# The scores of every pair one slot early, across jobs too, and the last additions on VectorE

**Profile.** One profiled execution on the slowest core, in us unless ns is written; L12 is line 12 of the kernel. 1 busy time (PEld: TensorE's weight loads), 2 busy tenths in 40 slices (PEclk: granted clock), 3 DMA queues, 4 the chain that ended last, 5 costly groups with the idle time before them and its releaser, 6 DMA issues.

```text
span 829.9 us, 19929 instructions
## 1 busy us (share of the span) xinstructions
PE 701.2 (84%) x7442; PEld 477.4 (58%) x7443; DVE 505.4 (61%) x1126; ACT 370.4 (45%) x831; POOL 277.0 (33%) x396
## 2 busy tenths in 40 slices
PE   3999999999899899999997889950479999999950
PEld 2566666665666556566564556640346766667740
DVE  4577776766676565757666485738825445444437
ACT  4455555545354445453525433442324444444424
POOL 6001020102101212313212241122667777777633
PEclk9999999999999899999999899965579999999995
DMA  4308000000000010010101001010121111111118
GB/s 109 109 22 246 16 15 25 15 24 15 14 24 15 18 45 2 27 38 23 40 15 35 5 15 40 27 51 1 60 88 48 50 49 47 47 51 48 43 60 267
DMA packets 36734, 39.15 MB, mean 47 GB/s; under 512 B 11792, under 2 KB 26960, under 8 KB 36528
## 3 DMA queue, kind: packets, MB, share of 16 engines
q1 hardware_dynamic: 32112, 28.74, 11.3%
q0 software_dynamic: 4544, 9.32, 3.8%
HBM read 20.80 MB, written 10.94 MB: 38 GB/s over the span
## 4 chain that ended last, share of the span: by engine, by line
PE 60%; DVE 17%; issue 7%; POOL 7%; ACT 5%; DMA 2%; SPq 0%; DVEq 0%; POOLq 0%; ACTq 0%
PE ps_s L663 11%; PE ring L1058 7%; PE ring L1042 7%; PE ps_s L1030 6%; PE ring L679 6%; PE ring L1008 5%; DVE rmax L1213 5%; DVE shifted L1217 5%; PE ring L671 4%; PE ring L932 3%; POOL room L595 2%; PE ring L995 2%; PE ps_s L1020 2%; PE ring L941 2%; ACT fres L1108 1%
## 5 line engine op out<-in xcount | busy, mean ns | idle before, releaser
L1213 DVE TENSOR_REDUCE rmax<-ps_s 128x16 f32<-128x1024 f32 x96 | 116.8, 1217 | 77.2 <-PE ps_s L1030 77.2
L1093 ACT ACTIVATE probsT<-ring 128x512 f32<-128x512 f32 x192 | 104.1, 591 | 132.7 <-PE ring L1042 132.6
L1058 PEld LDWEIGHTS ring<-vbd,probsT 128*64 128x64 f32 x3072 | 99.6, 140 | 53.6 <-issue 35.7
L1217 DVE TENSOR_TENSOR shifted<-ps_s,rmax 128x1024 f32<-128x1024 f32 x96 | 117.6, 1225 | 9.9
L1058 PE MATMUL ring<-vbd,probsT 128*64 128x18 f32 x3072 | 108.6, 214 | 4.6 <-DVE att L1228 2.0
L1042 PE MATMUL ring<-const,shifted 128*128 128x128 f32 x768 | 108.6, 286 | 0.0
L663 PE MATMUL ps_s<-w_exp,room 128*128 x284 | 106.6, 499 | 0.6 <-ACT room L713 0.6
L1030 PE MATMUL ps_s<-room,qT 64*64 64x512 f32 x768 | 100.6, 604 | 0.0
L746 DVE SCALAR_TENSOR_TENSOR room<-room,ps_s 128x384 f32<-128x384 f32 x71 | 39.3, 554 | 99.9 <-ACT room L719 99.9
L1042 PEld LDWEIGHTS ring<-const,shifted 128*128 128x128 f32 x768 | 85.4, 144 | 3.4 <-issue 0.5
L616 POOL DMA_INDIRECT y_dram<-room,scatter_rows x71 | 69.9, 984 | 44.0 <-DVE room L755 42.8
(11 more groups left out here) (176 smaller groups left out, 958.2 us busy)
## 6 DMA issues: line engine op xcount, KB each, us to landing
room<-kS SPq DMA_DIRECT2D x192, 32.0 KB, 1.9
room<-y_dram SPq DMA_DIRECT2D x16, 256.0 KB, 6.2
room<-in_x SPq DMA_DIRECT2D x8, 256.0 KB, 3.7
hn_dram<-hn SPq DMA_DIRECT2D x8, 256.0 KB, 2.3
base_dram<-base SPq DMA_DIRECT2D x8, 256.0 KB, 2.4
room<-base_dram SPq DMA_DIRECT2D x1, 2048.0 KB, 8.0
out<-room SPq DMA_DIRECT2D x8, 256.0 KB, 3.6
cin<-in_ctx SPq DMA_DIRECT2D x8, 192.0 KB, 3.1
```

The costliest lines, as they stand in the source:

```text
L1058: last = mm(ring[u.bank][rows, c:c + 2 * (D + 1)], probsT[p % 2][:, k, rows], vbd[r][:, at:at + 2 * (D + 1)], start=True, stop=True)
L1093: nc.scalar.activation(probsT[p % 2][:, 4 * g:4 * g + 4, :], ring[u.bank][:].rearrange("p (k c) -> p k c", c=P), ACT.Exp, scale=SCALE)\
L1213: V.reduce_max(rmax[p % 2][:], ps_s[p % 2][:], AX.X).then_inc(rmax_ready, 1)
L1217: V.tensor_tensor(shifted[p % 2][:], ps_s[p % 2][:], rmax[p % 2][:].unsqueeze(2).broadcast_to([P, HEADS, SEQ]), ALU.subtract)\
```

**Old kernel.**

| what | value |
|---|---|
| median of 3 runs | 831.12 us (828.6 to 832.57) |
| profiled execution, its own time | 831.9 us |
| its span, first to last instruction | 829.9 us |
| mean granted TensorE clock | 0.928 of full speed |
| busy PE, DVE, ACT, POOL | 84%, 61%, 45%, 33% of the span |
| chain that ended last | PE 60%, DVE 17%, issue 7%, POOL 7%, ACT 5%, DMA 2% |

**Reference program.**

```python
x = x + self_attn(layernorm(x))            # 16 heads of 8, causal
x = x + cross_attn(layernorm(x), ctx_768)  # q from x, k and v from ctx, then relu MLP 128-256-128
x = x + ffn(layernorm(x))                  # h = z + attention(rmsnorm(z)), causal, with rotary q and k
                                           # y = h + moe(rmsnorm(h)): 8 experts of 384, top 2
```

**Patch.** In `walk` the scores and the shift of the following pair are now issued ahead in every slot, also in a job's last one, where the following pair is the first of the next job. Before, the last slot issued the next job's first scores behind its transposes, and the next slot began with the second pair's scores. At the end of the program all eight joining additions are on VectorE, and `combine_pool` is gone.

```diff
     for n in range(N_JOBS):
         for p in range(SUB):
-            if p < SUB - 1:
-                scores(n, p + 1)
+            following = (n, p + 1) if p < SUB - 1 else (n + 1, 0)
+            if following[0] < N_JOBS:
+                scores(*following)
             steps(steps_at(n, p, 0))
-            if p < SUB - 1:
-                shift(n, p + 1)
+            if following[0] < N_JOBS:
+                shift(*following)
             if p > 0:
                 attend(n, p - 1)
             elif n > 0:
                 attend(n - 1, SUB - 1)
             exps(n, p)
-            if p == SUB - 1 and n + 1 < N_JOBS:
-                scores(n + 1, 0)
-                shift(n + 1, 0)
             steps(steps_at(n, p, 1))
...
         for t in range(TILES):
-            if t in POOL_SUMS:
-                sp.wait_ge(summed_pool, POOL_SUMS.index(t) + 1)
-            else:
-                sp.wait_ge(summed, t + 1 - len([x for x in POOL_SUMS if x < t]))
+            sp.wait_ge(summed, t + 1)
             sp.dma_start(out_t[t], residual[:, t * SUB:(t + 1) * SUB, :]).then_inc(stored, 16)
...
-            if t in POOL_SUMS:
-                continue
             dve.wait_ge(weighed, (t + 1) * SUB)
             dve.wait_ge(first_added, (t + 1) * SUB)
             sl = slice(t * SUB, (t + 1) * SUB)
             V.tensor_tensor(residual[:, sl, :], y0[:, sl, :], y1[:, sl, :], ALU.add).then_inc(summed, 1)
-
-    def combine_pool(pool):
...
-        combine_pool(pool)
```

More of the change, by code:

```diff
@@ L409, in _build @@
     PARTS = 8
-    POOL_SUMS = (0, 1, 3, 4, 6)
     base_loaded = sem("base_loaded")
@@ L416, in _build @@
     summed = sem("summed")
-    summed_pool = sem("summed_pool")
     stored = sem("stored")
```

**Predicted.** In the attention walk only TensorE's idle time, clock and order could yield gains, with VectorE's queue late. Terms 2.8 + 0.8 + 2.5 + 2.2 - 1.1 - 1.1 + 1.1 = 7.2 us gave 824.0 us, range 818.5 to 829.5.

**Effect.** New time over old: 0.9863, so faster.

| | before | changed |
|---|---|---|
| median | 831.85 us (828.6 to 832.9, 4 runs) | 820.1 us (819.95 to 822.47, 4 runs) |
| profiled execution, its own time | 831.9 us | 819.95 us |
| its span | 829.9 us | 818.1 us |
| mean granted clock | 0.928 | 0.935 |

The ratio is 0.9863, with a 95% interval of 0.983 to 0.9897: faster by 11.4 us (8.6 to 14.1), where 7.1 were forecast. The direction was right and the time lies in the range, but near rival (b) (819 us) and just outside the band of the forecast itself (821 to 827.5).

What follows compares the result with a forecast made beforehand.

Steps and rivals of the forecast that it cites:

- rival (b): Walk: fewer, shorter waits also remove two of six clock drops, 5 us more gained, 819 us; chance 0.13.
- Fourth slot: Last slot of a job: early scores cover TensorE's waits before the attention product; gain 2.8 us, job 23's 0.84 stays.
- Early jobs: Three waits of 0.27 us before `cT`, caused by VectorE's queue behind two shifts, go; gain 0.8 us.
- Rotary successors: Jobs 10, 15, 17, 19, 21: VectorE's train comes 0.54 us earlier in four, 0.34 in job 21; gain 2.5 us.
- Late `xT` in jobs 9, 12 and 14: The chain to the late `xT` starts earlier, 0.75 us each; gain 2.2 us of waits.
- rival (a): Walk: waits only move, gains before a late `xT` return as longer waits there; 828.6 us, chance 0.21.
- Losses: Walk: splitting two pairs' scores costs 1.1 us, the late normalisation holding its ring bank longer another 1.1 us.
- Rival (c): 23 boundaries: late normalisation frees its bank 2.5 us later; slower by 0.5% from 0.54 us average wait; chance 0.05.
- Tail: End of program: five additions moved from GpSimd to VectorE cost 2.79 us instead of 3.86; gain 1.1 us.
- The clock: Walk: about 27 us at half clock, worth up to 13.6 us; counted as none lost or gained.

Runs made afterwards that it cites:

- e9: Changed kernel with VectorE's old order in the fourth slot (normalisation ahead of the next job's first shift): 819.42 us, ratio 0.9826 to the kernel before.
- e1: Changed walk with the old additions (five on GpSimd): 821.48 us, ratio 0.9875 to the kernel before.
- e2: Walk of the kernel before with the new additions, all eight on VectorE: 831.5 us, ratio 0.999 to the kernel before.
- e7: Changed kernel with the new order only at boundaries into jobs 1 to 11: 828.3 us, ratio 0.9943 to the kernel before.
- e11: Kernel before with the rotary steps `ap`, `xT`, `k` and `kr` half a slot later: 824.34 us, ratio 0.9913 to the kernel before.
- e5: Changed kernel with the rotary steps `ap`, `xT`, `k` and `kr` half a slot later: 817.96 us, ratio 0.9834 to the kernel before.
- e3: Kernel before with the fourth pair's scores computed twice in the eight jobs two ahead of a rotary one: 823.9 us, ratio 0.9919.
- e8_second_half: Changed kernel with the new order only at boundaries into jobs 12 to 23: 824.12 us, ratio 0.9886 to the kernel before.
- e6_shift_first: Changed kernel with the second pair's shift ahead of `q`'s rope product on VectorE: 820.04 us, ratio 0.9827 to the kernel before.
- e4_fill_after: Changed kernel with the fourth pair's scores computed twice in the eight jobs two ahead of a rotary one: 819.74 us, ratio 0.9842 to the kernel before.
- e10_late_xT_old_dve: Changed kernel with rotary steps half a slot later and VectorE's old fourth-slot order: 808.36 us, ratio 0.971 to the kernel before.

**Why the prediction was right, and what it missed.**

**Fourth slot, 2.8 us: right, 2.5 us measured.** 3.7 us of waits became 1.2, of which 0.84 is job 23's as forecast. The remaining 0.35 is a new one in job 12 that I had not seen.

**Early jobs, 0.8 us: right.** The three waits before `cT` are gone, and nothing took their place.

**Rotary successors, 2.5 us: right, 2.1 us measured.** Most of it are the four waits of 0.45 us before `oT`, which are gone. Those before `v` fell only from 1.20 us to 1.12 in job 10, 1.19 in jobs 15, 17 and 19, and 1.01 in job 21. The three waits of 1.03 us before `qr` stayed, as said. The train came earlier by 0.53 us in job 10, as forecast, but by 0.46 in jobs 15, 17 and 19 and 0.19 in job 21, where I had 0.54 and 0.34.

**Late `xT` in jobs 9, 12 and 14, 2.2 us: right, 2.25 us.** 1.90, 2.35 and 1.91 us became 1.23, 1.45 and 1.23. That refutes rival (a), by which these waits would have kept or grown. In jobs 16, 18, 19 and 21 the wait before `xT`, and in job 20 the one at L973 ahead of it, kept their length (1.46 to 2.78 us); the sum had counted no gain there.

**Losses, 2.2 us: near by luck.** Both halves were mis-sized, and the errors cancel in part. The 1.1 us for splitting the scores does not show where it can be seen (the first half of the walk, TensorE busy 0.45 us less). The 1.1 us for the late normalisation was too little: its new waits are 2.5 us. The new wait before `xT` in jobs 16 and 18 was 0.76 us for 0.68, and the 0.3 us that I set against it did not come, since the 1.46 us wait for the factors stayed. `q`'s waits were 0.19 us in jobs 12, 20 and 22 and 0.37 in job 13, 1.0 us together, where I had 0.1 to 0.2 in three of them: job 12's I had missed. e9 shows that their cause is the one named. Rival (c), a wait on average of over 0.54 us at all 23 boundaries, did not come near: there were six waits, 2.5 us in all. And no scores waited for keys. The 0.57 us before `v` in job 13 is a loss that the sum did not have.

**Tail, 1.1 us: right, 20.77 - 19.62 = 1.15 us measured** in one pair of profiles (1.2 to 1.9 with e1 and e2), where e2's runs could not tell it from nothing. Two of the additions waited 0.17 and 0.46 us for ScalarE, which the term had left to cover.

**The clock, "I count none lost or gained": this step failed.** It was the one term that I set by declining to choose. Six slow stretches became two, 17 us fewer at half clock. That is at most 8.5 us, and 6.8 to 8.3 by the prices read from e7. The busy time agrees: of the 7.7 us that TensorE is less busy in the walk, 7.2 are in the half with the slow stretches. The idle time gave less than its terms: 4.7 us, where they had 8.3 less 1.1 of new waits, 7.2. So 12.35 us of walk are 4.7 of waits, 0.45 of order at full clock and some 7.2 of clock, where the sum had 7.2, -1.1 and nothing. e11 against e5 puts order and tail at 6.4 us or, without the clock, down to 4.7, where I had 7.2. The time lies in the range because the range took in most of rival (b); the forecast itself missed, by the clock.

The executions agree: over 23 runs of the kernel before, time goes with the mean clock (827.6 us at 0.936, 838.18 at 0.922, about 0.7 us for 0.001), and the medians of the clock are 0.929 before and 0.936 after, 0.007 or 5 us. e3 shows the cause and not only the company: work put into the waits, at its own price of some 9 us, gave 6.7 us. That is rival (b), which I had at 0.13 because a wait of 2.78 us had been followed by no drop.

What I took as evidence against the clock was evidence for chance in it. The wait of 2.78 us in job 19 was followed by none before and by one in the changed kernel. e7 has a drop in job 19 and none in job 20, the kernel before the reverse, with the same instructions in both. So a single wait tells of no drop for sure. The sum of the waits does not either. Here are the waits of TensorE from job 0's first transposes to job 23's, and the slow clock between them, one execution each, in us:

| version | waits | slow clock |
|---|---|---|
| before | 32.5 | 27.3 |
| e8_second_half | 31.0 | 10.2 |
| e7_first_half | 29.5 | 23.9 |
| changed | 27.9 | 10.2 |
| e9_old_dve | 25.5 | 13.7 |
| e11_late_xT_before | 25.4 | 17.1 |
| e6_shift_first | 25.3 | 13.7 |
| e3_fill_before | 25.2 | 3.4 |
| e5_late_xT | 21.6 | 13.7 |
| e4_fill_after | 19.4 | 13.7 |
| e10_late_xT_old_dve | 16.9 | 13.7 |

The kernel before waits most and has most slow clock, and every version that waits less has less of it. But below the changed kernel's 27.9 us less waiting brought no less slow clock, e3 apart. The Trainium skill (TensorE: Matmul & The Clock Gate, Part 1) states the direction, that the slow clock is the default and activity releases it. The step from the kernel before to the changed one and e3 bear it out; e4, e5, e6, e9 and e10 show no further gain by it. Which waits count, how a drop is decided at one wait and not at an equal one, and whether the new order took its drops away by shorter waits alone, stays open.

**What to carry to other kernels.**

Where the granted clock drops behind waits of the engine, give the drops a term in the sum, with its own range, and do not set it to nothing: here each cost 0.40 to 0.49 of its length. How many go was not in proportion to the waiting taken away, so let their number be what is uncertain. Issuing a dependent chain's head one slot early pays for the waits that it covers, and each reader that falls behind it holds a buffer longer: look in the ring at who takes that buffer next. Two edits on top of this change gained 0.7 us (e9) and 2.1 us (e5) in medians, or 3.1 and 2.4 by their ratios, and together (e10) 11.7 or 12.7. At least 1.1 us of that is one edit's gain that had been held up at the `xT` waits that the other removed. A version that is no faster alone is worth a run with its neighbour.

**What had not been expected of the hardware.**

- Some 9 us of repeated matmuls, placed where TensorE waited, took the kernel from 831.84 to 823.9 us in medians, 6.7 us by the ratio, through the clock (e3). In the walk of the kernel before, TensorE was busy 487.76 of 523 us, and still 27 us ran at 1.2 GHz.
- Stretches of 6.8 us at 1.2 GHz cost 3.1 and 2.7 us and one of 3.4 us cost 1.7, with the same instructions around them (e7 and the kernel before). A wait of 0.57 us in job 13 appeared only where no slow stretch covered it.
- Equal waits were not followed by equal clocks: 2.78 us before `xT` by transposes of 0.63 us in one kernel and of 1.09 in the other.
- GpSimd's additions of 1.26 us had held VectorE up by 0.93 to 1.07 us each, more than the 0.72 that I had counted for VectorE to do such an addition itself; with them gone, four scaled additions take 1.13 to 1.14 us without exception.
